# Decoder layer on eight cores: token sums as transposes, a split warm-up, the first score unit in four row tiles, query halves in two banks, and centring work moved to GpSimd

## The chip, the cores and the metric

The kernel runs on the 8 cores of one Trainium2 chip. Each core computes one of the 8 batch elements, with no traffic between cores. The metric is the device time in microseconds of the slowest core; lower is better. All arithmetic before the expert layer is float32, the routed experts are bfloat16.

## The reference, cut to what matters

One decoder layer of width 256 on 112 tokens per core, with a normalisation after each of its three parts: a linear attention with two key and value sets, a cross attention over 375 context tokens, and a mixture of 8 experts of which each token uses 2.

```python
x = _layernorm(x + attn(x))                       # linear attention
x = _layernorm(x + xattn(x, ctx, mask))           # 16 heads of 16 over 375 context tokens
x = _layernorm(x + ffn(x))                        # 8 experts, top 2, and a shared one

# attn: q and the two k, v sets contain the tokens themselves
q  = x + x @ Wq.T + bq
ks = x + x @ Wk[i].T + bk[i];  vs = x + x @ Wv[i].T + bv[i]      # i = 0, 1
q, ks = unit_norm_per_head(silu(q) + 0.5), unit_norm_per_head(silu(ks) + 0.5)
out = q @ prod_i(ks[i].T @ vs[i] * scale)         # per head, 16 x 16 states
out = layernorm(out, ln_g, ln_b) @ Wo.T + bo

# xattn
scores = where(mask, clip((q @ k.T) / 4, -100, 100), -inf)
out = softmax(scores) @ v @ wo.T + bo
```

## The kernel before

Features lie on the 128 partitions in two tiles (`CT = 2`), tokens in the free dimension, and weights arrive as `[128, 2, 256]`. Each engine has one program written by hand, in order; semaphores (`wait_ge`, `then_inc`) set all waits. There is no scheduler. The weights come in over two queues: SyncE issues `first` (tokens, identity, biases), the two key weights `wk`, `wq`, `wv`, the context `cc`, `wk2`, and then the later ones; GpSimd issues the expert weights `wu` in two parts (`expert_weights`), then `wd` and `wdl`.

TensorE (block `@block.tensor`) runs like this:

- `keep_warm(8, ...)` multiplies zeros, 512 columns at a time, while the first transfer is on its way.
- `add_tokens` puts a residual (tokens plus a bias, `x_b[n]`, made by VectorE, ScalarE and GpSimd) token-major into a PSUM bank: for each of the two feature tiles a float32 product of the columns with the identity. The projection (`product`, L691) then accumulates onto it. Six sums are made this way (K0, K1, Q, V1, V0, O1), 12 products in all.
- After K0, K1 and Q, ScalarE takes the tanh and square, VectorE the gate, the sums of squares and a short root iteration, which ends in `yn` (L512). TensorE meanwhile does the V product (L744) and the first half of the cross-attention keys (L753), and then the states (L769).
- `output_mean` (L759), the queries times states (L787, L791), the first output product (L691) and two normalisations in VectorE lead to the tokens `x1`. On the way GpSimd takes two inverse roots (`rstd`, L283).
- The tokens are transposed (L705), the cross-attention queries are made from them (`queries`, L691), then VectorE makes `qz` (`queries_out`, L583): the query columns copied for four heads, with zeros where the head is another.
- The scores: six units (`UNITS`), each 125 context tokens by 8 heads by 112 queries, over two PSUM banks. A unit is two products of 64 rows by 448 columns (`score`, L853). ScalarE takes `exp` of each (L389), VectorE the limit and mask (`pr`, L593), and `weigh` (L869) multiplies by the values. Units 0 and 5 are handled in halves by ScalarE and VectorE.
- The tail: `rows_of` (L880), VectorE's division, `columns_of` (L885), `residual_rows` (L916: `x1b` times the identity, into the bank of the second output), `centred_columns` (L897), `second_output` (L890), and after that the experts.

`score_at = [6, 3, 0]` gives the first bank of unit u as `score_at[u % 3]`.

## Time and profile before

| | us |
|---|---|
| median of 3 runs | 54.15 |
| lowest and highest of them | 54.15, 56.0 |
| the profiled execution | 54.52 |
| its span on the slowest core (core 1) | 52.7 |
| its spans on all eight cores | 51.7 to 52.7 |
| TensorE matmul busy | 45.1 (86%) |
| VectorE busy | 30.2 (57%) |
| ScalarE busy | 23.5 (45%) |
| GpSimd busy | 12.8 (24%) |

The span is the time from the first to the last instruction of a core, and the profiled execution's own time lies 1.8 us above it. TensorE's busy share counts a product from its start to the end of its drain, so 86% does not mean that it multiplies for 86% of the time. Times in the rows are microseconds from the start of the span unless marked ns; L691 is line 691 of the listing.

### The profile page before, as it was taken

To read this page: it belongs to the slowest core of one execution; us is meant where nothing else is said; L and a number is where in the kernel's file an instruction comes from. 1 tells how busy PE (TensorE), PEld (TensorE's weight loads), DVE (VectorE), ACT (ScalarE), POOL (GpSimd) and SP (SyncE) were. 2 spreads that over 40 slices of the span, in tenths; PEclk is the share of its full clock that TensorE was granted. 3 is DMA by queue.
4 is the path that set the end of the run, shared out by engine and by line. 5 is a ranking of instruction groups with operands and counts; after the bars stand their busy time and mean duration, and the time that the engine had idled before them with its cause. 6 is when DMAs were issued, how large, how long until landed. Compare 5 with 4: busy or idle time off the path is not lost.

```text
span 52.7 us, 1009 instructions; the slowest of 8 cores (51.7 to 52.7 us)
## 1 busy us (share of the span) xinstructions
PE 45.1 (86%) x371; PEld 32.1 (61%) x371; DVE 30.2 (57%) x87; ACT 23.5 (45%) x53; POOL 12.8 (24%) x31
## 2 busy tenths in 40 slices
PE   3992889999999999999999998989899999996000
PEld 1321558898669986739542645666597679994000
DVE  0007702368976666498818999932375978863420
ACT  4605002563672050424269999052019989660000
POOL 5706900024000038575000000000045490000400
PEclk9999999999999999999999999999999999999995
DMA  0597999999899984149999999999895000000002
GB/s 0 129 38 186 306 322 335 276 286 323 254 286 268 202 154 113 18 37 145 114 119 120 124 157 209 137 149 174 146 190 106 12 0 0 12 0 0 0 12 75
DMA packets 4743, 7.30 MB, mean 138 GB/s; under 512 B 309, under 2 KB 3106, under 8 KB 4610
## 3 DMA queue, kind: packets, MB, share of 16 engines
q0 software_dynamic: 2336, 2.88, 38.8%
q1 hardware_dynamic: 2402, 4.35, 29.8%
q8 instruction: 3, 0.05, 0.4%
q14 instruction: 2, 0.02, 0.1%
HBM read 10.00 MB, written 0.11 MB: 192 GB/s over the span
## 4 chain that ended last, share of the span: by engine, by line
PE 44%; DVE 15%; issue 14%; DMA 12%; ACT 5%; POOL 4%; POOLq 1%; SPq 1%; DVEq 0%; ACTq 0%
PE bank L691 13%; DMA wk<-in_w_k 12%; DVE pr L593 10%; PE bank L811 5%; PE bank L753 5%; ACT ex L389 4%; POOL xs L317 4%; PE bank L699 3%; PE bank L744 3%; PE bank L897 2%; PE bank L769 2%; PE bank L853 2%; PE bank L759 2%; POOLq L68 1%; DVE yo L545 1%
## 5 line engine op out<-in xcount | busy, mean ns | idle before, releaser
L283 POOL TENSOR_TENSOR rstds<-var_eps,neg_half 112x1 f32<-112x1 f32 x4 | 2.3, 568 | 28.0 <-DVE var_eps L540 22.1
L593 DVE TENSOR_TENSOR pr<-ex,bound 125x448 f32<-125x448 f32 (+1 forms) x8 | 6.3, 853 | 1.6 <-ACT ex L389 1.6
L389 ACT ACTIVATE ex<-bank,shift_col 125x448 f32<-125x448 f32 (+1 forms) x8 | 5.9, 823 | 0.7 <-PE bank L853 0.7
L853 PE MATMUL bank<-qz,kT 64*125 64x448 f32 x24 | 5.2, 559 | 0.0
L699 PE MATMUL bank<-fst,x_b 128*112 128x128 f32 x24 | 3.8, 283 | 1.2 <-DVE x_b L474 1.0
L699 PEld LDWEIGHTS bank<-fst,x_b 128*112 128x112 f32 x24 | 3.2, 176 | 2.4 <-DMA fst<-in_first 1.6
L711 PE MATMUL bank<-zeros 128*128 128x512 bf16 x9 | 3.7, 566 | 0.9 <-POOL zeros L266 0.9
L474 DVE TENSOR_SCALAR x_b<-fst 128x112 f32<-128x112 f32 x2 | 1.2, 638 | 4.3 <-DMA fst<-in_first 4.3
L462 DVE SCALAR_TENSOR_TENSOR y<-th,bank 112x256 f32<-112x256 f32 x3 | 1.3, 421 | 4.1 <-ACT th L325 4.1
L448 ACT ACTIVATE hr<-bank 128x336 bf16<-128x336 f32 x8 | 3.3, 450 | 0.6 <-PE bank L691 0.6
L853 PEld LDWEIGHTS bank<-qz,kT 64*125 64x125 f32 x24 | 2.2, 183 | 2.1 <-issue 2.1
L869 PE MATMUL bank<-pr,va 125*32 125x112 f32 x96 | 3.2, 264 | 0.3 <-DVE pr L593 0.3
L869 PEld LDWEIGHTS bank<-pr,va 125*32 125x32 f32 x96 | 2.1, 109 | 2.2 <-DVE pr L593 1.2
L325 ACT ACTIVATE th<-bank 112x256 f32<-112x256 f32 x3 | 1.2, 384 | 4.9 <-PE bank L691 4.9
L691 PE MATMUL bank<-xsT,wu 128*128 128x112 bf16 x48 | 3.3, 212 | 0.0
L288 POOL DMA_DIRECT2D wu<-in_w_up x2 | 2.1, 1028 | 4.9 <-DMA cc<-in_ctx_cols 4.9
L811 PE MATMUL bank<-wv,cc 128*125 128x256 f32 x12 | 3.1, 381 | 0.0
L991 PE MATMUL bank<-wd,h 128*112 128x256 bf16 x16 | 2.9, 273 | 0.0
L753 PE MATMUL bank<-cc,wk 128*128 128x376 f32 x8 | 2.9, 479 | 0.0
L691 PEld LDWEIGHTS bank<-xsT,wu 128*128 128x128 bf16 x48 | 2.8, 97 | 0.0
L711 PEld LDWEIGHTS bank<-zeros 128*128 128x128 bf16 x9 | 1.1, 136 | 2.5 <-issue 1.7
L664 DVE TENSOR_TENSOR h<-hr 128x336 bf16<-128x336 bf16 x8 | 2.4, 326 | 0.5 <-ACT hr L448 0.5
(137 smaller groups left out, 93.4 us busy)
## 6 DMA issues: line engine op xcount, KB each, us to landing
wu<-in_w_up POOLq DMA_DIRECT2D x1, 1056.0 KB, 12.9
wd<-in_w_down POOLq DMA_DIRECT2D x1, 1024.0 KB, 17.6
wk<-in_w_k SPq DMA_DIRECT2D x3, 256.0 KB, 6.3
wq<-in_w_q SPq DMA_DIRECT2D x2, 256.0 KB, 7.8
wv<-in_w_v SPq DMA_DIRECT2D x1, 512.0 KB, 7.4
wo<-in_w_o SPq DMA_DIRECT2D x2, 256.0 KB, 9.3
sd<-in_sh_down SPq DMA_DIRECT2D x1, 384.0 KB, 12.7
wdl<-in_w_down_last POOLq DMA_DIRECT2D x1, 384.0 KB, 19.2
```

Of the source, the lines that this page charges most:

```text
L389: nc.scalar.activation(ex[u][:, halves].rearrange("p n h s -> p n (h s)"), banks[0:KP, first_bank + halves.start:first_bank + halves.stop, ...
L448: nc.scalar.activation(hr[:, e], tiled(up_bank[e % 3][:, 0:HT * S], HT), ACT.Relu).then_inc(e_relu, 1)
L593: nc.vector.tensor_tensor(pr[u][:, halves].rearrange("p n h s -> p (n h) s"), ex[u][:, halves].rearrange("p n h s -> p (n h) s"), limit, A ...
L664: nc.vector.tensor_tensor(h2[:, e], hr[:, e], hr[:, e], ALU.mult).then_inc(e_sq, 1)
L691: last = nc.tensor.matmul(dst, lhs(t), rhs(t), start=start and t == 0, stop=stop and t == CT - 1)
L699: last = nc.tensor.matmul(dst[:, t * P:(t + 1) * P], cols[:, t, :], ident, start=start and t == 0, stop=stop and t == CT - 1)
L711: nc.tensor.matmul(to[:, :], zeros[:, 0:1].broadcast_to([P, P]), zeros[:, 0:1].broadcast_to([P, 512]), start=True, stop=True)
L753: return nc.tensor.matmul(key_bank[t][:, 0:TP], wk2[:, k, t * P:(t + 1) * P], cc[:, k, :], start=k == 0, stop=k == CT - 1)
L811: return nc.tensor.matmul(value_bank[kt][0:KP, at:at + C], cc[:, t, kt * KP:(kt + 1) * KP], wv2[:, t, :], start=t == 0, stop=t == CT - 1)
L853: last = nc.tensor.matmul(bank[score_at[u % 3] + half][0:KP, 0:W], kT[rows, t, kt * KP:(kt + 1) * KP], qz[rows, t, :, :], start=True, stop ...
L869: last = nc.tensor.matmul(weigh_bank[t][32 * h:32 * (h + 1), half * S:(half + 1) * S], va[:, kt, (2 * t + half) * HG + h, :], pr[u][:, hal ...
L991: last = nc.tensor.matmul(bank[5][0:S, 0:C], lhs, rhs, start=False, stop=e == E - 1 and ht == HT - 1)
```

## The change

The computation stays the same. What changes:

1. `add_tokens` and `residual_rows` carry `is_transpose=True`: the same operands, as transposes.
2. `keep_warm` uses 128 columns instead of 512; 26 of them at the start instead of 8, and the single one behind the K1 sum is gone.
3. TensorE's order at the start: the mean of the second output bias (`mean_mat` times the bias, until now beside L759 and one column wide) comes first and is 112 columns wide; then the Q sum and the K0 sum, the K0 product, the K1 sum, the K1 product. VectorE computes `b_o2c` from that mean behind its first `gate`.
4. GpSimd waits for `a_wo` (the end of the first output product) ahead of the second part of the expert up weights.
5. `queries(0)` and `queries(1)` write different banks, and each raises `q_mm`, so `queries_out(0)` waits for the first half alone.
6. Score unit 0 is four products of 32 rows by 224 columns in four banks. The banks of the score units, of the values and of `weigh` are dealt out anew, and the waits with them.
7. The two `wo2c` centrings move from VectorE (L574) to GpSimd.

```diff
-        score_at = [6, 3, 0]
+        score_at = [4, 0, 4, 6, 0, 4]
+        query_bank = [bank[2], bank[3]]
...
-        weigh_bank = [bank[5], bank[2]]
+        weigh_bank = [bank[3], bank[2]]
         key_bank = [bank[3], bank[4]]
-        value_bank = [bank[5], bank[5], bank[1]]
+        value_bank = [bank[1][:, 0:C], bank[1][:, C:2 * C], bank[0][:, C:2 * C]]
...
             rstd(0)
+            pool.wait_ge(a_wo, 1)
             expert_weights(1)
...
+            pool.wait_ge(c_o2mean, 2)
+            for t in range(CT):
+                nc.gpsimd.tensor_scalar(wo2c[:, t, :], wo2[:, t, :], o2_mean[:, t:t + 1], None,
+                                        ALU.subtract).then_inc(c_o2c, 1)
...
             gate(0)
+            dve.wait_ge(c_b2mean, 1)
+            nc.vector.tensor_tensor(b_o2c[:, :], fst[:, F_B + B_O2 * CT:F_B + (B_O2 + 1) * CT],
+                                    bank[7][:, 0:1].broadcast_to([P, CT]), ALU.subtract).then_inc(c_b2c, 1)
             gate(1)
...
-            dve.wait_ge(c_o2mean, 2)
-            for t in range(CT):
-                nc.vector.tensor_scalar(wo2c[:, t, :], wo2[:, t, :], o2_mean[:, t:t + 1], None,
-                                        ALU.subtract).then_inc(c_o2c, 1)
...
-                query = bank[2][:, t * S:(t + 1) * S].unsqueeze(1).broadcast_to([P, HG, S])
+                dve.wait_ge(q_mm, t + 1)
+                query = query_bank[t][:, t * S:(t + 1) * S].unsqueeze(1).broadcast_to([P, HG, S])
...
                     last = nc.tensor.matmul(dst[:, t * P:(t + 1) * P], cols[:, t, :], ident, start=start and t == 0,
-                                            stop=stop and t == CT - 1)
+                                            stop=stop and t == CT - 1, is_transpose=True)
...
-            keep_warm(8, bank[3])
+            keep_warm(26, bank[3])
...
-            keep_warm(1, bank[3])
...
-            queries(0)
+            queries(0).then_inc(q_mm, 1)
             queries(1).then_inc(q_mm, 1)
...
+                if u == 1:
+
+                    pe.wait_ge(v_out[0], 1)
                     pe.wait_ge(v_out[KT - 1], 1)
...
+                if u == 2:
+                    pe.wait_ge(b_exp, parts_to(0, 0))
+                if u == 3:
+                    pe.wait_ge(b_exp, parts_to(0, 1))
+                if u >= 4:
                     pe.wait_ge(b_exp, parts_to(u - 3, 1))
...
+                if u == 0:
+                    for quarter in range(4):
+                        rows = slice(quarter * P // 4, (quarter + 1) * P // 4)
+                        hs = slice(quarter % 2 * 2, quarter % 2 * 2 + 2)
+                        last = nc.tensor.matmul(bank[score_at[u] + quarter][0:KP, 0:W // 2],
+                                                kT[rows, t, kt * KP:(kt + 1) * KP], qz[rows, t, hs, :], start=True,
+                                                stop=True, tile_position=(quarter * P // 4, 0))
```

TensorE at the start of the program, before the change (`x_b0`, `x_b1`, `x_b2` are the tokens plus the K0, K1 and Q bias):

```order
L711 MATMUL bank<-zeros 128x512 [waits c_zeros]
L711 MATMUL bank<-zeros 128x512 x7
L699 MATMUL bank<-fst,x_b0 112x128 [waits c_x_b0,l_first]
L699 MATMUL bank<-fst,x_b0 112x128 [waits c_x_b0]
L699 MATMUL bank<-fst,x_b1 112x128 [waits c_x_b1]
L699 MATMUL bank<-fst,x_b1 112x128
L711 MATMUL bank<-zeros 128x512
L691 MATMUL bank<-wk,fst 112x256 [waits l_k0]
L691 MATMUL bank<-wk,fst 112x256
L699 MATMUL bank<-fst,x_b2 112x128 [waits c_x_b2]
L699 MATMUL bank<-fst,x_b2 112x128
L691 MATMUL bank<-wk,fst 112x256 [waits l_k1]
```

And after it, the same place:

```order
L718 MATMUL bank<-zeros 128x128 [waits c_zeros]
L718 MATMUL bank<-zeros 128x128 x25
L698 MATMUL bank<-fst,mean_mat 128x112 [waits c_ones,l_first]
L698 MATMUL bank<-fst,mean_mat 128x112
L706 MATMUL bank<-fst,x_b2 112x128 [waits c_x_b2]
L706 MATMUL bank<-fst,x_b2 112x128
L706 MATMUL bank<-fst,x_b0 112x128 [waits c_x_b0] x2
L698 MATMUL bank<-wk,fst 112x256 [waits l_k0]
L698 MATMUL bank<-wk,fst 112x256
L706 MATMUL bank<-fst,x_b1 112x128 [waits c_x_b1]
L706 MATMUL bank<-fst,x_b1 112x128
L698 MATMUL bank<-wk,fst 112x256 [waits l_k1]
```

The bias mean and the Q sum moved ahead of the first wait for a weight, the K1 sum moved behind the K0 product, and the warm product between the sums is gone.

TensorE from the query products to the third score unit, before (`wv2` rows are `values`, L853 rows are `score`; two rows of L853 are a unit):

```order
L691 MATMUL bank<-x1T,wq2 128x112 [waits x1T_ready,l_q2]
L691 MATMUL bank<-x1T,wq2 128x112 x3
L811 MATMUL bank<-wv2,cc 125x256 [waits a_oT1,l_v2]
L811 MATMUL bank<-wv2,cc 125x256
L853 MATMUL bank<-qz,kT 125x448 [waits q_out,k_out0,c_o1c]
L853 MATMUL bank<-qz,kT 125x448
L853 MATMUL bank<-qz,kT 125x448 [waits k_out1]
L853 MATMUL bank<-qz,kT 125x448
L853 MATMUL bank<-qz,kT 125x448 [waits v_out2,x1T_ready]
```

After:

```order
L698 MATMUL bank<-x1T,wq2 128x112 [waits x1T_ready,l_q2]
L698 MATMUL bank<-x1T,wq2 128x112 x3
L814 MATMUL bank<-wv2,cc 125x256 [waits l_v2]
L814 MATMUL bank<-wv2,cc 125x256
L861 MATMUL bank<-qz,kT 125x224 [waits k_out0,k_out1,q_out,c_o1c,a_xb]
L861 MATMUL bank<-qz,kT 125x224 x3
L867 MATMUL bank<-qz,kT 125x448 [waits v_out2,v_out0]
L867 MATMUL bank<-qz,kT 125x448
L867 MATMUL bank<-qz,kT 125x448 [waits b_exp]
```

Unit 0 is four narrow products, and the wait for the last values copy (`v_out2`) moved from unit 2 to unit 1; the values still stand between the queries and the scores.

GpSimd from its first inverse root to `gate_half`, before:

```order
L283 TENSOR_TENSOR rstds<-var_eps,neg_half 112x1 [waits n_stat0,c_ones]
L288 DMA wu<-in_w_up 128x12x352
L283 TENSOR_TENSOR rstds<-var_eps,neg_half 112x1 [waits n_stat1]
L297 DMA wd<-in_w_down 128x4096
L298 DMA wdl<-in_w_down_last 96x2048
L302 TENSOR_TENSOR x1b<-x1T,b_o2c 128x224 [waits c_b2c,x1T_ready]
L306 TENSOR_SCALAR gate_half<-sm 128x16 [waits l_small]
```

After:

```order
L284 TENSOR_TENSOR rstds<-var_eps,neg_half 112x1 [waits n_stat0,c_ones]
L289 DMA wu<-in_w_up 128x12x352 [waits a_wo]
L284 TENSOR_TENSOR rstds<-var_eps,neg_half 112x1 [waits n_stat1]
L299 DMA wd<-in_w_down 128x4096
L300 DMA wdl<-in_w_down_last 96x2048
L304 TENSOR_TENSOR x1b<-x1T,b_o2c 128x224 [waits c_b2c,x1T_ready]
L309 TENSOR_SCALAR wo2c<-wo,o_mean 128x256 [waits c_o2mean]
L309 TENSOR_SCALAR wo2c<-wo,o_mean 128x256
L313 TENSOR_SCALAR gate_half<-sm 128x16 [waits l_small]
```

The second root stands behind an issue that now waits for TensorE, and two centrings stand ahead of `gate_half`.

## Rows read from the trace of the kernel before

**Rows 1.** The chain of waits, core 1: start us, us, what.
```profile
1.18 6.12 DMA wk<-in_w_k
...
7.34 1.12 PE bank L691 x4
8.46 0.44 PE bank L699 x4
...
11.06 0.87 PE bank L699 x8
...
13.66 1.26 PE bank L753 x4
...
14.97 1.13 PE bank L769 x8
...
16.29 0.35 PE bank L691 x4
16.65 0.97 PE bank L759 x4
...
18.49 1.73 PE bank L691 x8
...
24.82 0.88 PE bank L811 x4
25.70 1.03 PE bank L853 x4
...
26.81 2.07 ACT ex L389 x3
...
28.90 5.17 DVE pr L593 x6
...
35.01 0.22 PE bank L916 x2
35.23 0.22 PE bank L880 x2
```
**Rows 2.** TensorE in order of time, before the first weight: start, us, group, idle before.
```profile
0.88 3.30 PE L711 MATMUL bank<-zeros 128*128 128x512 bf16 x8 [0.88 <-POOL zeros L266]
5.15 0.90 PE L699 MATMUL bank<-fst,x_b 128*112 128x128 f32 x4 [0.97 <-DVE x_b L474]
...
6.79 0.38 PE L711 MATMUL bank<-zeros 128*128 128x512 bf16 x1
```
**Rows 3.** The warm line alone: ns of one (min/median/max), first and last start.
```profile
L711 PE MATMUL bank<-zeros x9: 379/634/634, 0.9 to 6.8; 128*128 128x512 bf16 x9
```
**Rows 4.** VectorE in order of time, 14 to 28 us.
```profile
14.40 1.10 DVE L512 SCALAR_TENSOR_TENSOR yn<-y,rn 112x256 f32<-112x256 f32 x3
16.67 0.42 DVE L524 TENSOR_TENSOR st<-bank,st 128x256 f32<-128x256 f32 x1
24.86 1.28 DVE L583 SCALAR_TENSOR_TENSOR qz<-bank,sm 128x448 f32<-128x448 f32 x2 [0.25 <-PE bank L691]
```
**Rows 5.** GpSimd in order of time, the same stretch.
```profile
19.79 1.07 POOL L288 DMA_DIRECT2D wu<-in_w_up  x1
21.70 0.56 POOL L283 TENSOR_TENSOR rstds<-var_eps,neg_half 112x1 f32<-112x1 f32 x1 [0.84 <-DVE var_eps L540]
```
**Rows 6.** ScalarE in order of time, the same stretch.
```profile
25.74 0.37 ACT L347 COPY va<-bank 125x256 f32<-125x256 f32 x1 [1.43 <-PE bank L811]
```
**Rows 7.** Transfers of the three `wk` loads, issue to landing, us.
```profile
DMA to landing us min/median/max: 6.1/6.3/9.0
```
**Rows 8.** Core 1: stretch, length, busy us (x) by engine, clock, DMA share, GB/s.
```profile
40.00:42.00 2.00, 2.00 (x10) 1.22 (x10) 1.70 (x9) 1.93 (x8) 0.64 (x3) 1.00 0.19 37
```
**Rows 9.** Core 2, the end of the program, the same columns.
```profile
48.00:50.00 2.00, 0.00 (x0) 0.00 (x0) 0.70 (x3) 0.00 (x0) 0.57 (x1) 1.00 0.00 0
50.00:52.00 2.00, 0.00 (x0) 0.00 (x0) 0.00 (x0) 0.00 (x0) 0.00 (x0) 0.52 0.20 57
```
**Rows 10.** The expert down products: ns of one, first and last start.
```profile
L991 PE MATMUL bank<-wd,h x16: 270/272/275, 44.6 to 48.0; 128*112 128x256 bf16 x16
```

More of the change, by code:

```diff
@@ L341, in first_values_out @@
                 act.wait_ge(v_mm[1], 1)
-                nc.scalar.copy(va[:, 0:2, :, 0:D], value_bank[0][0:KP, :].rearrange("p (k h d) -> p k h d", k=2, d=D)).then_inc(
+                nc.scalar.copy(va[:, 0:2, :, 0:D], bank[1][0:KP, :].rearrange("p (k h d) -> p k h d", k=2, d=D)).then_inc(
                     v_out[0], 1)
@@ L387, in exponential @@
                 act.wait_ge(b_score, u + 1)
-                first_bank = score_at[u % 3]
-                nc.scalar.activation(ex[u][:, halves].rearrange("p n h s -> p n (h s)"),
-                                     banks[0:KP, first_bank + halves.start:first_bank + halves.stop, 0:W], ACT.Exp,
-                                     bias=shift_col[0:KP, :], scale=0.25).then_inc(b_exp, 1)
+                at = score_at[u]
+                if u == 0:
+                    at += 2 * halves.start
+                    scores = banks[0:KP, at:at + 2 * (halves.stop - halves.start), 0:W // 2]
+                    dst = ex[u][:, halves].rearrange("p n (m h) s -> p (n m) (h s)", m=2)
+                else:
+                    scores = banks[0:KP, at + halves.start:at + halves.stop, 0:W]
+                    dst = ex[u][:, halves].rearrange("p n h s -> p n (h s)")
+                nc.scalar.activation(dst, scores, ACT.Exp, bias=shift_col[0:KP, :], scale=0.25).then_inc(b_exp, 1)
             def attended(t):
@@ L725, in _ @@
                 a_proj, 1)
-            pe.wait_ge(c_x_b[B_Q], CT)
-            add_tokens(gated_bank[2][0:S, 0:C], x_b[B_Q], start=True)
+            pe.wait_ge(c_x_b[B_K1], 1)
+            add_tokens(gated_bank[1][0:S, 0:C], x_b[B_K1], start=True)
             pe.wait_ge(l_k[1], 16)
@@ L777, in _ @@
             last.then_inc(a_qTmm, 1)
-            pe.wait_ge(c_ones, 4)
-            product(bank[7][:, C:C + 1], lambda t: mean_mat[:, :],
-                    lambda t: fst[:, F_B + B_O2 * CT + t:F_B + B_O2 * CT + t + 1]).then_inc(c_b2mean, 1)
             output_mean(0)
@@ L847, in score @@
                     pe.wait_ge(q_out, t + 1)
-                if u >= 3:
-                    pe.wait_ge(b_exp, parts_to(u - 3, 1))
-                for half in range(2):
-                    rows = slice(half * P // 2, (half + 1) * P // 2)
-                    last = nc.tensor.matmul(bank[score_at[u % 3] + half][0:KP, 0:W], kT[rows, t, kt * KP:(kt + 1) * KP],
-                                            qz[rows, t, :, :], start=True, stop=True)
+                if u == 2:
[3 more added lines that the diff above has]
+                if u >= 4:
+                    pe.wait_ge(b_exp, parts_to(u - 3, 1))
+                if u == 0:
+                    for quarter in range(4):
[4 more added lines that the diff above has]
+                                                stop=True, tile_position=(quarter * P // 4, 0))
+                else:
+                    for half in range(2):
+                        rows = slice(half * P // 2, (half + 1) * P // 2)
+                        last = nc.tensor.matmul(bank[score_at[u] + half][0:KP, 0:W], kT[rows, t, kt * KP:(kt + 1) * KP],
+                                                qz[rows, t, :, :], start=True, stop=True)
                 last.then_inc(b_score, 1)
@@ L915, in residual_rows @@
             def residual_rows(t):
-                nc.tensor.matmul(sum_bank[0:S, t * P:(t + 1) * P], x1b[:, t, :], ident, start=t == 0, stop=False)
+                nc.tensor.matmul(sum_bank[0:S, t * P:(t + 1) * P], x1b[:, t, :], ident, start=t == 0, stop=False,
+                                 is_transpose=True)
             columns_of(0)
```

34 lines of the change are left out of this document (14 added, 20 removed).

## The prediction

> **What bounds the kernel now.** I read the chain of waits of the slowest core first. It opens with the transfer of the first key weight, which lands at 7.30, and then TensorE carries it almost alone until the first score unit is done [rows 1]. From there `exp` of unit 0 and half of the next (26.81, 2.07 us) and VectorE's six `pr` steps (28.90, 5.17 us) carry it; from 34.6 on, TensorE and VectorE take turns. So work taken off TensorE between 7.3 and 26.7 counts, unless something that runs beside it ends just as late. That is the second thing to read, in the order-of-time views of VectorE and GpSimd: the first `yn` is done at about 14.40 + 0.42 = 14.82, and TensorE starts the states at 14.97, so that wait is almost exactly filled by L753 [rows 1, 4]. `qz` starts at 24.86 and takes 0.68 for its first half: done at 25.54, and TensorE starts the scores at 25.70 [rows 1, 4].
>
> **Token sums as transposes.** A sum today is two float32 products of 128 columns in two passes each: 0.44 us as L699 x4. L880 is two true transposes, also 128 columns wide: x2 and 0.22 us, against 0.22 for half a sum in L916 [rows 1]. So a sum falls from 0.44 to 0.22 us. Behind the K0 product stand today the Q, V1, V0 and O1 sums (0.44 + 0.44 + 0.87 = 1.75); after the change K1, V1, V0 and O1 (0.87). Up to the states TensorE thus has 0.87 less to do. But the path goes through VectorE: its root iteration starts from the Q product, ahead of which stand two sums today and two halved ones after, so `yn` comes only 0.44 earlier, at 14.38 instead of 14.82. TensorE would be free at 14.92 - 0.87 = 14.05 and waits for it. **Gain at the states: 0.44.** The inserted `b_o2c` runs in VectorE's gap behind the first gate, where it costs nothing as long as K1 is not earlier; its operand, the bias mean, is made before the first weight lands.
>
> What is late next are the transfers. The last `wk` load landed 9.0 us after its issue at 3.5, at 12.5 [rows 7]; L753 would now start at 13.66 - 0.87 = 12.79 [rows 1]. The cover is 0.3 us. Where a core gets its weights later, part of the 0.44 is lost; I take the loss as 0 and keep 0.3 for the range.
>
> **Start of the program.** On core 1 the K0 product waits for its weight (L691 at 7.34), so nothing ahead of it counts. The 26 narrow warm products at the slow clock should take 26/32 of the 3.30 us of eight wide ones [rows 2], 2.7 us, and end near 3.6 instead of 4.2. The bias mean (four passes, 0.35 us in rows 1, perhaps twice that at the slow clock) and two sums (one began at 5.15, rows 2, when its tokens were there) fit ahead of 7.3. On cores whose first weight comes early the K0 product can now start once VectorE's K0 tokens are there, without the K1 sum and the warm product (0.38, rows 2) ahead of it; that shortens cores which are not the slowest.
>
> **Bias mean moved.** 0.35 us at 16.29 go, and L759, which ran to 16.65 + 0.97 = 17.62, ends at 17.27 [rows 1]. But L787 behind it also needs `st`, done at 16.67 + 0.42 = 17.09 [rows 4]. L759's last pass leaves the array free for its successor about 0.17 before its end, so TensorE is ready at 17.10 and `st`, with its semaphore, at 17.15: L787 gains 0.3, less a start from an empty pipe. VectorE's `wo1c` and the statistics behind it move with L759. **Gain 0.27.** From there to `x1T` each step waits for the one before and moves along.
>
> **GpSimd's second issue.** It waited for nothing at 19.79 and took 1.07 [rows 5]. After the change it starts with `a_wo`, which is 18.49 + 1.73 = 20.22 on the old clock [rows 1]; behind it on GpSimd stands the second inverse root, and VectorE's normalisation waits for that. 20.27 + 1.07 = 21.34 lies 0.36 ahead of 21.70, when the root began [rows 5]. Cost 0, cover 0.36. The expert weights start 0.45 later against the rest of the program; DMA share was 0.19 in 40 to 42 [rows 8] and the first down product starts at 44.6 [rows 10], after the change about 43.4. Over 1 us of cover: cost 0.
>
> **Query halves.** `queries_out(0)` starts about 0.45 us earlier (four of eight passes), but TensorE has L811 (0.88 us, until 25.70) between queries and scores. `qz` was ready 0.1 us ahead of that end. Gain 0.05.
>
> **Unit 0 in four row tiles.** Today: 1.03 us for four passes of 448 columns in two row tiles [rows 1]. That is two passes of 448 one after the other in each tile, the two tiles side by side: 0.38 a pass (a pass of 128 columns is 0.44 / 4 = 0.109 in the sums, and 448 is 3.5 times that), and the rest is the start and the drain. With four tiles overlapping, two passes of 224 take 0.38 in place of 0.76. Against it stand eight weight loads instead of four, 0.05 to 0.1. If four tiles overlapped no better than two, it would be 0.75 + 0.1, a loss of 0.1. The nearest row is the two-tile unit itself, which does overlap, so I take **0.31**, range -0.1 to 0.38. [...]
>
> The added waits: unit 1 needs the last values copy, 25.74 + 0.37 = 26.11 on the old clock [rows 6]; unit 0 would end at about 26.3. Unit 1 then ends near 27.25 and its `exp` can't start before both halves of unit 0 are through ScalarE (two thirds of a microsecond each, from 26.45 to 27.7). Cover 0.45. Units 2 and 3 wait for halves of unit 0's `exp`, with as much cover. So the whole chain of `exp` and `pr` moves by what unit 0 gives.
>
> **Centres on GpSimd.** Two steps off VectorE between `x1` and `qz`; it needs the time only because `qz` now can start earlier. On GpSimd they end around 26, needed at 35.5. Cost 0. If they held VectorE's `qz` up, the 0.45 of the query halves is the cover.
>
> **Residual rows.** Two halves of 0.22 (L916) become 0.11 each in the tail [rows 1], but the rows and columns around them wait for ScalarE and VectorE. Gain 0.05.
>
> **Sum.** 0.44 + 0.27 + 0.05 + 0.31 + 0.05 = 1.12. The profiled execution took 54.52 (span 52.7 plus 1.8), so 53.4; the median of the runs shown is 54.15, and the same terms apply there: **53.0**.
>
> **Rivals.** *The clock.* [...] The change makes the start thinner: warm products end earlier, the product at 6.79 is gone, sums are half as long, and TensorE rests from about 5.9 (the K0 tokens let it go on at about the time of today's first sum) to 7.34. If the clock falls there, or rises later on one core, the stretch from 7.34 runs at half speed. A slow stretch as long as the one at the start (0.88 to about 3.8, 2.9 us) does 1.45 us of work and so costs 1.45 on the path: 54.15 - 1.12 + 1.45 = **54.5, slower than before**. It decides once a slow stretch on the slowest core is longer than 2 x 1.12 = 2.2 us. For it: less work than before in the same gap. Against it: before, TensorE had a gap of 0.97 us there too [rows 2] and kept the clock. [...] Chance 0.2.
>
> *Transfers bind.* All cores wait for weights and the 0.44 goes: 53.5. For: 0.3 us cover on core 1. Chance 0.1.
>
> *Row tiles don't overlap in fours*, or their loads queue: 0.31 becomes -0.1: 53.4. Chance 0.08.
>
> **How the numbers follow.** The summed case has 0.6, with its own range 52.5 to 53.4: up because of transfers or loads, down because in the runs shown the slowest core may not wait for the first weight and then gains up to 0.5 more at the start. 2% of 54.15 is 1.08, about what a measurement of this kernel can tell from no change: the line is at 53.07, inside that case. Of its 0.6 I put 0.48 below the line. Rivals two and three fall within 2%, the clock mostly too (0.14), else slower (0.06); a small rest, 0.02, for slower by what I don't see. Faster 0.48, same 0.44, slower 0.08. The range 52.4 to 54.5 takes in the clock case's time.
>
> **What would show it.** Right: L706 x2 in about 0.22; the states at about 14.5 on a core whose K0 product starts at 7.3; L793 0.7 earlier than L787 was; unit 0 about 0.7 us long; `ex` starting 1.1 earlier and the `pr` chain still 5.2 long. Wrong: products behind 7.3 that take twice their time (clock); idle time of TensorE ahead of L753 with a DMA as releaser; the second root on GpSimd later than VectorE's statistics by more than 0.1; `exp` of unit 1 waiting for TensorE.

## The result and the profile after

The changed kernel takes 54.30 us (median of 20 runs, 53.48 to 55.35), the kernel before 54.88 beside it (20 runs). The ratio is 0.988, 95% interval 0.984 to 0.991: 0.67 us faster, where 1.12 was forecast. The time lies in the range, the direction is right, the size is little more than half. The ratio compares executions in which no core was held back much, the medians take in all; executions in which two neighbouring cores ran at a clock near 0.84 (1 of 6 of the control below, none of 69 of the kernel before) are in the medians, and those two cores are in no share of cores.

The profiled execution took 54.31. First the view of all cores: span and mean granted clock.
```profile
core 0: 52.1 us, clock 0.984
core 1: 50.3 us, clock 0.996
core 2: 50.6 us, clock 0.994
core 3: 50.9 us, clock 0.983
core 4: 51.1 us, clock 0.995
core 5: 50.2 us, clock 1.000
core 6: 50.8 us, clock 0.993
core 7: 52.5 us, clock 1.000
```
Before, the eight spans were 51.7 to 52.7. Six of eight are now at 50.2 to 51.1, and two are not; the metric is the slowest. Over all 26 runs of the changed kernel the typical core (the median of all cores and runs) stands at 50.9, and in 69 runs of the kernel before at 51.9: **the typical core gained 1.0 us, nearly the sum of 1.12. The slowest gained about 0.6: the cores of an execution now lie further apart**, and other ones are last in each run.

A core more than 1 us above the typical one is called a slow core below: 5 in 100 before (30 of 552), 15 in 100 after (31 of 206); on the one chip for which the cores of both are on record it is 7 of 96 and 4 of 46. Slow cores are not what is missing from the forecast, though. In executions without one (46 of 69 before, 9 of 26 after) the slowest core stands at 52.4 and 51.7, 0.7 apart, and the typical one at 51.9 and 50.8, 1.1 apart. So 0.4 us is lost between the typical core and the slowest before any slow core counts.

The chain of waits on core 1, the core that answers to [rows 1]:
```profile
2.11 5.77 DMA wq<-in_w_q
7.93 1.13 PE bank L698 x4
...
10.95 0.20 DVE r L504
...
13.20 1.13 PE bank L778 x8
...
16.50 1.73 PE bank L698 x8
...
22.83 0.88 PE bank L814 x4
23.71 0.63 PE bank L861 x8
24.43 2.07 ACT ex L403 x3
26.52 5.17 DVE pr L601 x6
```
From the states (L778) to the output's product (L698 x8) it is 3.30 us; it was 18.49 - 14.97 = 3.52 [rows 1]: 0.22 of the 0.27 for the bias mean. Unit 0 (L861) takes 0.63 for 1.03, and from the start of L814 to the first `ex` it is 1.60 for 26.81 - 24.82 = 1.99: 0.39 for unit 0 and the query halves together, 0.36 forecast. The `pr` chain is 5.17 in both. From the states to the end it is 50.3 - 13.2 = 37.1 for 52.7 - 14.97 = 37.8, and it is 37.0 to 37.2 on seven of the eight cores, where all eight had 37.8. So the second half gave what was summed for it (0.68), on every core alike, and what sets the cores apart lies ahead of the states or is core 7's.

The chain of the slowest core, 7:
```profile
6.84 1.12 PE bank L698 x4
7.95 0.22 PE bank L706 x2
...
9.25 0.88 PE bank L698 x4
...
12.02 0.38 DVE r L504
...
14.21 1.13 PE bank L778 x8
...
30.12 1.28 PE bank L882 x47
31.40 1.39 issue
32.79 0.67 PE bank L882 x17
```
A sum is 0.22 (L706 x2), as forecast. This is the forecast's own case, a core that waits for its first weight and for no later one. From the start of the K0 product to the end of the Q product it takes 10.13 - 6.84 = 3.29, for 11.06 - 7.34 = 3.72 before [rows 1]: 0.43 gained of 0.44. To the states it takes 7.37 for 7.63, so 0.26 is left, since a step of the root iteration (`r`) took longer here.

In the middle of `weigh`, 47 products in, TensorE does nothing for 1.39 us while it waits for no engine and no load of data ("issue"). That is most of the 1.6 by which it lies above the typical core; its states also began 0.4 later than the median of the eight. The transfers' view has the cause beside it, core 7 from 29 to 32 us (queue, kind: packets, MB, share; from 18 to 29 us there is no packet of q8):
```profile
q0 software_dynamic: 511, 0.44, 114.3%
q8 instruction: 1, 0.02, 3.8%
```
q8 has packets of the kind "instruction" alone, and one is 0.02 MB here, 16,384 bytes in the trace: a block. On core 7 it began at 29.6 us and ended at 31.40, and the stall is from 31.40 to 32.79; in the kernel before it began at 19.3 to 20.6 and had ended by 21.5 on every core; its core 1 from 19 to 22:
```profile
q8 instruction: 1, 0.02, 2.4%
```
In every stall of this kind, on 6 profiled cores of two kernels, TensorE stopped between the same two of its instructions, number 442 and 443 in the trace counted from 0, whatever the code there was (`weigh` here, `rows_of` in the other kernel), and went on 1.3 to 1.6 us after the end of such a packet: presumably it waits there for a block of its own instructions, and the place is the edge of one. No view names the engine that a packet is for. Here the stall was 1.39 us.

Core 0 lags by another thing. TensorE in order of time:
```profile
5.99 1.13 PE L698 MATMUL bank<-wk,fst 128*112 128x256 f32 x4 [0.36 <-DMA wk<-in_w_k]
...
8.44 1.12 PE L698 MATMUL bank<-wk,fst 128*112 128x256 f32 x4 [1.10 <-DMA wk<-in_w_k]
...
13.21 1.50 PE L762 MATMUL bank<-cc,wk 128*128 128x376 f32 x4 [0.32 <-DMA wk<-in_w_k]
14.87 0.35 PE L778 MATMUL bank<-vs,yn 112*128 112x128 f32 x1 [0.15 <-DVE yn L527]
```
It waits for weights: the rival "transfers bind". And not on this core alone. Here are the head of core 4's chain, and of core 0's in the kernel before:
```profile
3.54 9.01 DMA wk<-in_w_k
...
12.68 1.50 PE bank L762 x4
14.18 0.89 PE bank L778 x8
```
```profile
0.73 3.47 DMA fst<-in_first
...
6.17 0.69 PE bank L699 x4
...
14.44 1.13 PE bank L769 x8
```
In two profiled executions of the changed kernel, this one and the control's, the chain up to the states starts on all 16 cores where a weight lands, on 14 of them a later weight than the first. In the kernel before it does so on one core of eight, core 1, from which the forecast was made; on the other seven the tokens' transfer or TensorE's own work led to the states. The states now begin at 13.15 to 14.87 us (12.99 to 14.62 in the control), for 13.93 to 14.97 before: the typical core is 0.65 earlier in this pair of executions, the last one 0.1.

GpSimd on core 1, which answers to [rows 5]:
```profile
10.78 0.98 POOL L289 DMA_DIRECT2D wu<-in_w_up  x1 [5.29 <-DMA cc<-in_ctx_cols]
...
18.54 1.08 POOL L289 DMA_DIRECT2D wu<-in_w_up  x1 [0.87 <-PE bank L698]
19.71 0.56 POOL L284 TENSOR_TENSOR rstds<-var_eps,neg_half 112x1 f32<-112x1 f32 x1
```
The later issue does not hold up the second root, but only just: it ends at 18.54 + 1.08 = 19.62, and VectorE's `var_eps` ends at 19.46 + 0.15 = 19.61. It began 0.31 after the output's product (16.50 + 1.73 = 18.23), where 0.05 had been taken. And the first issue (10.78 to 11.76) now runs beside VectorE's root iteration, which begins at 10.95. VectorE in order of time:
```profile
11.30 0.45 DVE L508 TENSOR_SCALAR re<-r 112x48 f32<-112x48 f32 x1
```
On core 7 `r` (12.02 in its chain) takes 0.37 in this view and on core 0 0.50; otherwise `re` takes 0.18 and `r` 0.19. In the kernel before two of eight cores had such a step too (0.32 and 0.35).

### The profile page after: what moved, and what is told of

Same layout as the page of the kernel before. It is cut to its first block, busy times and chain, and to the rows that moved or that the text cites. A ratio compares the mean times of both kernels' runs of the same rounds, so it can differ in the third digit from the quotient of the medians.

```text
span 52.5 us, 1023 instructions; the slowest of 8 cores (50.2 to 52.5 us)
## 1 busy us (share of the span) xinstructions
PE 43.4 (83%) x378; PEld 32.0 (61%) x378; DVE 29.5 (56%) x85; ACT 23.6 (45%) x53; POOL 14.7 (28%) x33
## 3 DMA queue, kind: packets, MB, share of 16 engines
q1 hardware_dynamic: 2402, 4.35, 29.6%
## 4 chain that ended last, share of the span: by engine, by line
PE 48%; issue 17%; DMA 11%; DVE 10%; POOL 4%; ACT 3%; POOLq 1%; SPq 1%; DVEq 0%
PE bank L698 13%; DMA wk<-in_w_k 11%; PE bank L867 8%; PE bank L814 5%; PE bank L882 5%; POOL xs L324 4%; PE bank L910 3%; PE bank L762 2%; PE bank L778 2%; PE bank L768 2%; PE bank L893 1%; PE bank L793 1%; POOLq L68 1%; PE bank L861 1%; DVE yo L560 1%
## 5 line engine op out<-in xcount | busy, mean ns | idle before, releaser
L284 POOL TENSOR_TENSOR rstds<-var_eps,neg_half 112x1 f32<-112x1 f32 x4 | 2.3, 568 | 25.2 <-DVE var_eps L555 19.3
L867 PE MATMUL bank<-qz,kT 64*125 64x448 f32 x20 | 4.4, 565 | 0.0
L718 PE MATMUL bank<-zeros 128*128 128x128 bf16 x26 | 3.0, 313 | 0.9 <-POOL zeros L267 0.9
L698 PE MATMUL bank<-xsT,wu 128*128 128x112 bf16 x48 | 3.3, 212 | 0.0
L698 PE MATMUL bank<-wk,fst 128*112 128x256 f32 x8 | 2.1, 390 | 1.4 <-DMA wk<-in_w_k 1.4
L718 PEld LDWEIGHTS bank<-zeros 128*128 128x128 bf16 x26 | 2.7, 148 | 0.9 <-POOL zeros L267 0.9
L814 PE MATMUL bank<-wv,cc 128*125 128x256 f32 x12 | 3.1, 381 | 0.0
L698 PEld LDWEIGHTS bank<-xsT,wu 128*128 128x128 bf16 x48 | 2.8, 97 | 0.0
L867 PEld LDWEIGHTS bank<-qz,kT 64*125 64x125 f32 x20 | 1.7, 182 | 1.7 <-issue 1.1
L814 PEld LDWEIGHTS bank<-wv,cc 128*125 128x125 f32 x12 | 2.1, 188 | 0.4
```

Of the source, the lines that this page charges most:

```text
L284: nc.gpsimd.tensor_tensor(rstds[m][:, :], var_eps[m][:, :], neg_half[0:S, :], ALU.pow).then_inc(n_rs[m], 1)
L698: last = nc.tensor.matmul(dst, lhs(t), rhs(t), start=start and t == 0, stop=stop and t == CT - 1)
L718: nc.tensor.matmul(to[:, 0:P], zeros[:, 0:1].broadcast_to([P, P]), zeros[:, 0:1].broadcast_to([P, P]), start=True, stop=True)
L814: return nc.tensor.matmul(value_bank[kt][0:KP, :], cc[:, t, kt * KP:(kt + 1) * KP], wv2[:, t, :], start=t == 0, stop=t == CT - 1)
L867: last = nc.tensor.matmul(bank[score_at[u] + half][0:KP, 0:W], kT[rows, t, kt * KP:(kt + 1) * KP], qz[rows, t, :, :], start=True, stop=True)
```

## The experiments

Each edit is of the changed kernel unless it says otherwise, each was timed beside the kernel before on the same chip. The share of slow cores is of all cores in all of a kernel's runs, each against its own typical core. The runs came in five sets, each on another chip, on which the kernel before had 2 to 8 slow cores in 100; the changed kernel ran again in the first set alone, so most shares below are set against its 15 in 100 across chips. Theories: A or A1, late instruction block; A2, the later issue of expert weights makes the block late; B, weights late on the same cores each time; D, GpSimd's issue; E, transposes leave the clock down; G, too little work at the start lets the clock rise late.

**The control.**

> The changed kernel once more, as the control of this set. Its first runs gave a ratio of 0.988 to the kernel before; the profile showed a typical core at 50.8 us against 52.2 before, but one or two of the eight cores at 52.3 to 53.6 in more than half of the runs. Theory A (the late instruction block): this comes again, on other cores: the median core near 51.0, the slowest near 52.5 in most executions, ratio 0.985 to 0.99. Theory B (weights that land late on particular cores): the slow cores are the same ones in every run. Expected: 0.988, slow cores that change from run to run.

Measured 53.83 us, ratio 0.990 (0.983 to 0.996), 4 slow cores of 46, on other places each time; in the profile core 6, at 51.8, again has TensorE idle for 1.7 us at the block's edge. B as recorded falls, for they are not the same cores. That weights hold cores back does not fall: here too the chain up to the states starts at a weight on all eight cores, and core 0, at 51.7, had its last `wk` load at 3.54 + 9.61 = 13.15.

**Eight wide warming products instead of 26 narrow.**

> [...] Theory A (late instruction block, because of where the request falls among the weights' traffic): single cores at 1.3 us above the others become rare, and the time falls by 0.3 to 0.7 us under the changed kernel's, ratio 0.975 to 0.983. Theory B (weights land late): the same as the changed kernel, since neither the traffic nor the order changes; where a core gets its first weight before 4.2 us, up to 0.1 is lost. Theory C (the narrow products keep the clock): nothing changes, the granted clock rises by 6 us either way.

```
-            keep_warm(26, bank[3])
+            keep_warm(8, bank[3])
```
`keep_warm` has 512 columns again in place of 128. Measured 56.41 against 54.37: much slower, against every theory's number. Four of eight cores stall at the edge of the block; core 5 in order of time:
```profile
32.06 0.32 PE L893 MATMUL bank<-fst,oT 128*112 128x128 f32 x1
34.54 0.46 PE L893 MATMUL bank<-fst,oT 128*112 128x128 f32 x1 [2.16 <-issue]
```
So the block exists as a cost by itself: with 36 instructions fewer the edge comes later in the work, and on these four cores the packet began at 30.7 to 32.0 us. I had expected the opposite sign. The start was sound here: the states began at 13.0 to 14.1 on all cores. The idle time is not all of the cost. Core 5 from 34 to 38 us (stretch, length, busy us and count by engine, clock, DMA share, GB/s):
```profile
34.00:38.00 4.00, 3.46 (x27) 2.65 (x28) 1.00 (x4) 0.70 (x2) 0.00 (x0) 0.57 0.93 157
```
The granted clock was 1.00 ahead of the gap and 0.57 behind it. On the three cores that stood idle for 1.81 to 2.16 us the clock fell so (to 0.50 for 3.4 us on each), and they needed 40.1 to 40.5 us from the states to the end; on the fourth, idle for 1.14, it did not, and it needed 38.6; the others 37.1 to 37.5.

**The same number of instructions, the wide work.**

> The changed kernel with the 8 wide warming products of before, followed by 18 of 32 columns: the same number of records as the changed kernel, with more work ahead of the first sum. If the changed kernel's slow cores are late clock rises (theory G): under 4 in 100 cores over 1 us, median 53.4 to 53.7. If they are late blocks (A1): as many as in the changed kernel, 10 to 16 in 100, each 1.2 to 1.6 us above, median 54.0 to 54.5. [...]

```
+            keep_warm(8, bank[3], 512)
+            keep_warm(18, bank[3], 32)
```
Median 54.49 (2 of 6 executions with the pair of cores near 0.84), slow cores 3 of 44, ratio 0.988 (0.983 to 0.993); the stalls of the kernel with eight products are gone from the profile. Between A1 and G it speaks for G, but 3 of 44 against 31 of 206 could be chance.

**Narrow products in the kernel before.**

> The kernel before with 26 warming products of 128 columns in place of the 8 of 512, nothing else: 18 products and so 36 TensorE records more ahead of everything. [...] Theory C (the clock): with the wide products gone the clock might rise later; then products behind 7 us take twice as long on some core.

Measured 55.58, ratio 1.025 (1.019 to 1.030): slower. No block was later than 24 us, so not A1. TensorE in order of time, core 5, then core 3:
```profile
6.76 1.91 PE L691 MATMUL bank<-wk,fst 128*112 128x256 f32 x4
8.46 1.06 PE L699 MATMUL bank<-fst,x_b 128*112 128x128 f32 x4
```
```profile
5.93 1.09 PE L691 MATMUL bank<-wk,fst 128*112 128x256 f32 x4
6.86 0.60 PE L699 MATMUL bank<-fst,x_b 128*112 128x128 f32 x4
```
Core 5 runs its first product in 1.91 and its sums in 1.06 where core 3 needs 1.09 and 0.60, 1.75 and 1.77 times as long, until about 10 us. Three of eight cores did so, and their states began at 15.7 to 16.0, the others' at 13.6 to 14.2. Over its six executions 25 of 48 cores stand above 52.9, 1 us over the typical core of the kernel before, where 11 of 136 do beside it. **This is my clock rival, at 2 us a core, for 1.45 estimated.** (The first rise is the first record of the granted clock, at 9.9 here; the clock column shows nothing ahead of it, so the durations have to be read.)

**More and smaller products.**

> The changed kernel with 60 warming products of 48 columns in place of 26 of 128: about the same time at the start, 68 TensorE records more ahead of everything. [...] Theory A1: the block is asked for so early that it either lands with the first weights, before 20 us, and no core stalls (53.2), or it still lands at 25 to 30 us and then meets a need that is 0.8 us earlier, so that stalls are more frequent than in the changed kernel and the median is 54.5 to 55.5. Theory A2 (the position in the program has nothing to do with it): the same as the changed kernel, 53.8 to 54.3. In each case a stall stands between records 442 and 443.

```
-            keep_warm(26, bank[3])
+            keep_warm(60, bank[3])
```
They are 48 columns wide, for 128. 54.63, slow cores 20 of 96. The block came at 12.5 to 19.1 us on all cores of the profile and none stalled. But three cores' clock rose at 10.0 to 10.4 and that of four more at 7.6 to 8.4: 60 products of 48 columns are also less work than 26 of 128.

**The same instructions, half the work.** The clearest of all.

> The changed kernel with its 26 warming products 64 columns wide in place of 128: the same instructions and records, half the work ahead of the first sum. Theory G (thin work lets the clock rise late): late rises become frequent, 3 or more of 8 cores in the profile with a rise near 10 us and the states 2 us later, over 30 in 100 cores more than 1 us above the typical fast one, median 54.5 to 56. Theory A1 (late blocks are the slow cores): as the changed kernel, 54.0 to 54.3, 16 in 100 slow. If the narrow products don't matter for the clock at all: the same or 0.1 faster.

```
-            keep_warm(26, bank[3])
+            keep_warm(26, bank[3], 64)
```
55.69 against 54.25. The clock rose at 7.3 to 11.2 us, on all eight cores later than on any core of the changed kernel's profile (4.7 to 6.3). Core 2:
```profile
0.89 1.57 PE L718 MATMUL bank<-zeros 128*128 128x64 bf16 x26 [0.89 <-POOL zeros L267]
...
6.30 2.05 PE L698 MATMUL bank<-wk,fst 128*112 128x256 f32 x4 [0.59 <-DMA wk<-in_w_k]
```
Nothing but the columns of the warming products differs, so the work ahead of the first weight decides when the clock rises. With the same number of instructions in all three, 3 of 44 cores stand above 51.9 with the wide products, 31 of 206 in the changed kernel and 35 of 96 here; that is G's best evidence. (The ratio of 0.993 rests on the two best of its twelve executions.)

The changed kernel's own two profiles show no late clock. It was caught in two variants with its very start, two_tiles and no_pool_wait below: three cores whose clock rose at 10.0 to 10.2, and one whose clock rose at 3.8, fell at 7.2 and rose again at 10.6, of 16. With expert_late's profile, free of both, that is 4 of 40 cores for the clock and 2 of 40 for the stall.

**Are transposes the reason?** First alone, in the kernel before:

> The kernel before with its token sums as transposes, nothing else. Theory E (transposes do the work but leave the clock down, so on some cores it rises only at about 10 us and the stretch to the states takes 2 us more): the typical core gains 0.2 to 0.4 us, to 51.7, but cores 2 us above it become more frequent than the 8 in 100 of the kernel before; median 54.3 to 55.5, slower or unclear. Theory F (as forecast): every core gains 0.4, median 53.9, as few slow cores as before. Theory A1 (late instruction block): 24 records fewer, the request comes later and no block is late, so as theory F.

Typical core 51.5 (0.4 less, as the sum has it), but 10 of 48 slow and the ratio 1.012 (1.005 to 1.019): slower. Then all plain again:

> The changed kernel with the six token sums as plain float32 products again (0.44 us each in place of 0.22), in the new order. It takes back the first term of the forecast. As forecast, the median core gets 0.4 us slower (two sums lie on the path from the first weight to the state, one more ahead of the query sum's user). Rival (transfers bind, the sums fill time in which TensorE waits for weights anyway): 0.0 to 0.15 slower. If the sums were as valuable as their whole time behind the first weight (four of them), 0.87.

53.49 against 54.37, ratio 0.986 (0.982 to 0.990), and **no slow core in 48**; typical core 51.1. That looks like theory E. The next pair tells E from G: 0.88 us of float32 products, or 0.88 us of transposes, ahead of the first weight, 16 instructions each.

> The changed kernel with four plain float32 products of 128 columns (0.88 us, 16 TensorE records) between the K0 token sum and the wait for the first key weight. Theory E (real products early keep or raise the clock): no core with a late rise; what stalls are left come from late instruction blocks; cores over 1 us above the typical one fall from 16 in 100 to under 6, and the median is 53.4 to 53.8 although the filling delays cores with an early weight by up to 0.8. Theory A1 (late block alone): as the next kernel, which has the same number of records.

> The same with eight transposes of 128 columns in place of the four products: the same time and the same 16 records, in the same place. Theory E: no help, 16 in 100 or more of the cores are over 1 us above the typical one, the median 54.2 to 55. Theory A1: the same as the kernel with four plain products, whatever that is. If TensorE's business alone sets the clock, transposes included, both are alike too.

```
+            for _ in range(8):
+                nc.tensor.matmul(bank[3][:, 0:P], ident, ident, start=True, stop=True, is_transpose=True)
             pe.wait_ge(l_k[0], 16)
```
The other kernel has four and no `is_transpose`. Real products: 53.81, 2 of 48 slow, ratio 0.988 (0.982 to 0.995). Transposes: 53.37, **0 of 48**, 0.985 (0.980 to 0.990). E falls: with transposes as filling the clock rose at 4.3 to 6.9 us on all cores, and with float32 products at 3.6 to 6.5. That holds as far as it goes: warming products ran ahead of both fillings. Time or number?

> The changed kernel with eight transposes (16 TensorE records) behind the first key product in place of ahead of it. Theory G (thin work ahead of the first product lets the clock rise late): no help, 10 to 20 in 100 cores over 1 us above the typical one, and 0.3 to 0.8 us more on the path where K1's weight is there; median 54.3 to 55.2. Theory A1 (the 16 records move the block so that it does not stall): no slow cores, 53.4 to 53.9.

The same eight behind the first key product: 54.59, 4 of 64 slow, 2.4 above in the mean. One of the profiled cores shows it, in the same columns:
```profile
4.00:7.00 3.00, 1.17 (x8) 0.62 (x6) 1.48 (x3) 0.26 (x1) 1.88 (x4) 1.00 0.85 264
7.00:10.00 3.00, 2.67 (x8) 2.12 (x9) 0.17 (x1) 0.38 (x1) 0.00 (x0) 0.53 0.99 335
```
TensorE was busy 1.17 of 3 us while it waited for the first weight, and the clock, which had risen at 3.8, fell at 7.2 and was at half right after. That fits the filling's place, ahead of the first weight, as what counts, but does not show it: 4 of 64 lies between 0 of 48 with the filling ahead and 31 of 206 without one, and chance could give either. All blocks were early in this one profile; with the same 16 instructions ahead of the weight 2 and 4 of 8 were late, without a stall.

**Two plain sums, the rest transposes.**

> The changed kernel with the two sums ahead of the first product (Q and K0) as plain float32 products and the four behind it as transposes. Theory E: these two are what the clock needs early; no late rises, typical core 50.9 as in the changed kernel, median 53.2 to 53.4, the best of all so far (all six plain: 53.49). Theory A1: 8 records more than the changed kernel, the late blocks and their stalls stay: 54.0. If the four transposes behind the first weight hold nothing: the same as with all six plain.

53.29, ratio 0.984 (0.978 to 0.990), 2 of 48 slow, by 1.2 at most, typical core 50.8. It is the best version that held in all its runs: 0.94 us under the kernel before in the medians of all runs (54.23), where the changed kernel is 0.58 under it (54.30 and 54.88). The ratios' intervals overlap, 0.978 to 0.990 and 0.984 to 0.991.

**Unit 0.**

> The changed kernel with the first score unit in two row tiles again (two products of 448 columns, its exp as before the change), and the wait of unit 2 with that of unit 3. It takes back one term of the forecast, 0.31 us. Theory A (the unit is on the path of every core and the term holds): from the start of the states to the end each core takes 0.3 to 0.4 us longer than the changed kernel's 37.2, and the fast runs are that much slower. Rival (exp of unit 0, in halves of other banks, sets the chain anyway): 0 to 0.1. Whatever the number of late instruction blocks, TensorE has four records fewer in the unit, so record 443, at which the stalls stood, moves on by four.

Typical core 51.7, ratio 1.013 (1.005 to 1.021); states to end 37.9 for 37.1. That is 0.8, not 0.3 to 0.4. From the start of `qz` to the first `ex` it is 2.34 for 2.00: 0.34, the term. The rest comes with my edit: unit 2 had to wait for both halves of `ex` of unit 0, and TensorE stands before it:
```profile
23.80 1.77 PE L865 MATMUL bank<-qz,kT 64*125 64x448 f32 x8
26.14 1.40 PE L865 MATMUL bank<-qz,kT 64*125 64x448 f32 x6 [0.57 <-ACT ex L403]
```

**GpSimd's issues.**

> The changed kernel without GpSimd's wait for the first attention's output ahead of the second issue of expert weights, so that this comes right behind the first inverse root, some 0.9 us earlier. [...] Theory A2 (the wait made the late blocks): none of the 8 cores gets the block later than 22 us, single slow cores go, and the median is 53.4 or less. [...]

54.37, slow cores 9 of 48, typical core 50.85 for 50.9; blocks late on 2 of 8, the clock late on one core and fallen at 7.2 on another. The wait costs nothing and makes nothing: A2 falls.

> The changed kernel with GpSimd's first issue of expert weights held until the state is masked (15.3 us in place of 11 to 12), ahead of the first inverse root. In the changed kernel it runs beside VectorE's root iteration, whose steps then took 0.38 to 0.51 us where they take 0.19 alone. Theory D (the issue on GpSimd slows VectorE beside it): each root iteration is 0.2 to 0.3 us shorter and every core's span falls by that: ratio to the kernel before 0.98 to 0.985. Theory B (transfers bind): the weights for values and keys land earlier without the expert traffic, and more than 0.3 is gained on cores that wait for them. Neither: no change from the changed kernel.

```
             pool.wait_ge(l_ctx, 16)
+            pool.wait_ge(a_st, 1)
             expert_weights(0)
```
The root's steps are at 0.19 and 0.18 on every core:
```profile
11.70 0.19 DVE L505 TENSOR_SCALAR r<-ss 112x48 uint32<-112x48 uint32 x1
...
12.05 0.18 DVE L509 TENSOR_SCALAR re<-r 112x48 f32<-112x48 f32 x1
```
From `r` to `yn` it is 1.44 us, as on six of eight cores of the kernel before, for 1.62 and 1.68 on cores 7 and 1 of the changed one. D holds for the steps, 0.2 to 0.3 us on the three of eight cores that it hit there and nothing on the others; the typical core is at 50.75 for 50.9, ratio 0.987 (0.980 to 0.993), and the slow cores are as many (9 of 48). Both good edits together:

> The changed kernel with the Q and K0 sums as plain products (53.29 us) and the first issue of expert weights behind the masked state (typical core 0.15 below the changed kernel's). If the issue on GpSimd slows the root iteration beside it, the two add up: typical core 50.6, median 53.1. If the gain of the later issue was chance: 53.3. Slow cores 0 to 4 in 100.

Typical core 50.75, 53.24, 0.983 (0.978 to 0.988), 2 of 52 slow. The two don't add up measurably. Two of its seven runs took 56.5 and 57.1, again with the pair of cores near 0.84, which plain_early's six did not show, so I don't call it better.

> The changed kernel with 8 wide and 18 small warming products and the Q and K0 sums as plain products. Theory G: no late rise at all; what slow cores are left are late blocks, 0 to 6 in 100; typical core 51.0, median 53.3 to 53.6. Rival: with the warming products ending at 4.6 us the sums come later and cores with an early weight lose 0.3, so that this is no better than the plain early sums alone (53.29).

Median 55.04: 53.15 to 53.5 in four runs, and the other four, 56.6 to 57.3, had the pair near 0.84. 1 slow core of 56, ratio 0.985 (0.980 to 0.991). No better than the plain early sums, as its rival said.

**Is the block late because of the expert weights?**

> The kernel with 8 wide warming products (blocks late on 4 of 8 cores, 56.4 us), with the second part of the expert weights and the down weights issued only after the last exp, at about 30 us in place of 19 to 22. These weights then land so late that the experts wait for them: the end is 4 to 8 us later, and only the first 32 us count. If the traffic of the expert weights holds up TensorE's block (A1): all 8 cores have it by 22 us, and none stalls at record 443. If the lateness has nothing to do with that traffic: 3 to 5 of 8 cores get it between 25 and 33 us, as before.

```
-            pool.wait_ge(a_wo, 1)
-            expert_weights(1)
             rstd(1)
...
+            pool.wait_ge(b_exp, 8)
+            expert_weights(1)
```
65.64, since the experts wait, as foreseen. Core 5, 22 to 30 us, in 40 slices of 0.2:
```profile
DMA  0000000000000000000000030000000000000000
q8 instruction: 1, 0.02, 0.9%
```
The only packet in 8 us is the block, at 26.6, with all queues empty; six of eight cores had it after 24 us. So it was not held up by traffic, and no view shows what it waited for. Theory A's mechanism falls, the stall stands. What sets the moment at which it comes I could not find. The block was late on no core in the old order (three kernels), nor in the new one with 68 instructions more ahead or with 16 more behind the first product, on 3 and 6 of 8 in the changed kernel's profiles, and on 6 of 8 with 36 fewer.

## Why the prediction came out as it did

- *The second half.* Right, term by term: 0.7 of 0.68 from the states to the end. Bias mean 0.22 of 0.27, unit 0 and query halves 0.39 of 0.36, residual rows within 0.03, `wo2c` at no cost. The second root also cost nothing, but by luck: of its cover of 0.36 about 0.01 was left.
- **The step that failed is the gain of 0.44 at the states, with "part of the 0.44 is lost; I take the loss as 0".** The sum was made on core 1 and carried over to the slowest of eight cores. The work itself came out of TensorE as worked out (0.43 on core 7). But the change also let the K0 product start at 5.3 to 6.0 on seven cores, for 6.4 to 7.3 before. From there on not TensorE's work but the landing of a later weight led to the states, on 14 of 16 profiled cores where it had been on none of eight. The last core's states moved by 0.1 (14.97 to 14.87), so the slowest core kept the second half's 0.7 and little more; 0.7 is also the gain in executions without a slow core. That is the rival "transfers bind", which I gave 0.1 and a time of 53.5, 0.65 under the kernel before; measured was 0.58 in the medians and 0.67 in the ratio. This is read from the traces: no run moved the key or value weights.
- *The typical core* came within 0.12 of the sum partly by luck: some 0.3 of its 1.0 lies ahead of the states, and on most cores that is the earlier first product less the waits for weights, not the path through the sums. The transposes themselves are worth 0.2 in the new order (plain_sums) and 0.4 in the old (before_transposes).
- *GpSimd's first issue* I costed nowhere: I followed the second issue and not what the first would run beside once VectorE was earlier. It took 0.2 to 0.3 on three of eight cores.
- *The clock.* The rival's mechanism is real, at 2 us a core: it needs less work ahead of the first weight, and the change has less. "Before, TensorE had a gap of 0.97 us there too and kept the clock" was read from one profile; in the kernel before 5 in 100 cores are slow, most of them by 1.9 to 2.3 us, which fits a late clock, though none was profiled. No run shows its 1.45, which was my estimate from a stretch of 2.9 us at half speed; in its place the runs showed a granted clock of 0.50 from 7.2 to 10.6 us on one core each of no_pool_wait and fill_late, and the 2 us. I gave the rival 0.2 as a case of its own; with eight cores it is a share, and at 15 in 100 a core, 1 - 0.85^8, some 7 in 10 executions have a slow one. But it is not what the forecast missed by. Of the 20 executions of the kernel before in the result's own comparison 11 lie above 54.8 too (the least with a slow core on record is 54.78), not many fewer than have a slow core in the changed one (14 of 20). The executions without a slow core have medians of 54.20 and 53.59, and there the gain is 0.6 as well.
- *Not foreseen:* the block of instructions. With 17 warming products more ahead of its edge it began at 18.6 to 29.6 us, for 19.3 to 20.6 before.
- *Row tiles* overlapped in fours: 0.6 for 1.03. That rival is out.

Open: which share of the changed kernel's slow cores is the late clock, which the block and which late weights; and whether earlier landings of the later weights would give the slowest core its 0.4.

## What to carry to other kernels

Where the time is the slowest of many cores, read the head of the chain on every core before adding up on one, and cost an edit at the start three times: for the typical core, for the core whose transfers land last, and for how often a core falls out. Work taken off an engine ahead of transfers that are nearly late gains only until they bind: of 0.44 the last core's states kept 0.1 here. What TensorE does while it waits for its first weight was not free to cut (half the columns: the clock rose at 7.3 to 11.2 us); it was safe to keep it filled until the weight was there, here with transposes too (0 slow cores of 48). And see where instructions come from: a view of the instruction queue beside an "issue" gap in the middle of a loop told more here than any dependency.

## What the runs showed of the hardware

- A late rise of TensorE's clock costs about 2 us on a core (states at 15.7 to 16.0 for 13.6 to 14.2), and halving the columns of the warming products alone moved the rise from between 4.7 and 6.3 us to between 7.3 and 11.2.
- The clock can also fall again in the wait for the first weight (risen at 3.8, fallen at 7.2, back at 10.6, on one core each of two kernels), and behind a stall: idle for 1.81 to 2.16 us on three cores and then a granted clock of 0.50 for 3.4 us, but not behind one of 1.14.
- Eight transposes in the gap kept the clock as well as four float32 products (rises at 4.3 to 6.9 and 3.6 to 6.5 us, 0 and 2 slow cores of 48).
- A block of 16,384 bytes of instructions began at 18.5 us on one core and at 32.0 on another in one execution (warm8), and at 18.3 to 27.3 where on one core no other packet ran in the 8 us around it (late_experts). Six cores on which it ended at 30.7 to 33.1 us had TensorE idle for 1.14 to 2.16 us between instructions 442 and 443.
- GpSimd's issue of a transfer beside VectorE made single steps of 0.18 and 0.19 us take 0.45 and 0.37 to 0.50, on three cores of eight and not on the others; with the issue held until later they took 0.18 and 0.19 on all eight.
- Four float32 products (two passes each) of 32 rows by 224 columns in four row tiles took 0.63 us, where two of 64 rows by 448 columns in two row tiles took 1.03.
